# Zero products ahead of the first real products of a fused attention and feed-forward kernel: two plain ones, or eight groups on all, 32 rows or 32 columns of the array

## The edit

VectorE also clears a second tile `zr` (128 x 512, type f32r) before its first step, and TensorE waits for both clears. The two products of zeros become eight groups: `whole` is one f32r product of 512 columns on the whole array; `rows` is four f32r products of 256 columns and four of 128, each on 32 rows of the array, the four into four banks; `columns` is four f32 products of 256 columns, each on 32 columns of the array, into 32 partitions each of one bank. They are issued in the order whole, rows, whole, columns, whole, rows, columns, whole.

```diff
+        zr = sb("zr", [P, CW], F32R)
...
             v.memset(qy[:, 0, :], 0.0).then_inc(zeros_ready, 1)
+            v.memset(zr[:].bitcast(F32), 0.0).then_inc(zeros_ready, 1)
...
-            pe.wait_ge(zeros_ready, 1)
-            for n in WARM:
-                nc.tensor.matmul(psum[:, 7, 0:n], qy[:, 0, 0:P], qy[:, 0, 0:n], start=True, stop=True)
+            def whole():
+                nc.tensor.matmul(psum[:, 7, :], zr[:, 0:P], zr[:], start=True, stop=True)
+
+            def rows():
+                for n in (256, 128):
+                    for g in range(4):
+                        at = slice(32 * g, 32 * g + 32)
+                        nc.tensor.matmul(psum[:, g, 0:n], zr[at, 0:P], zr[at, 0:n], start=True, stop=True)
+
+            def columns():
+                for g in range(4):
+                    at = slice(32 * g, 32 * g + 32)
+                    nc.tensor.matmul(psum[at, 4, 0:256], qy[:, 0, 0:32], qy[:, 0, 0:256], start=True, stop=True)
+
+            pe.wait_ge(zeros_ready, 2)
+            for front in WARM:
+                {"whole": whole, "rows": rows, "columns": columns}[front]()
...
-WARM = (512, 384)
+WARM = ("whole", "rows", "whole", "columns", "whole", "rows", "columns", "whole")
```

## What the kernel has to compute

```python
q, k, v = (einsum(x, W) + b for W, b in ((Wq, bq), (Wk, bk), (Wv, bv)))
k = irfft(rfft(kk) * rfft(k)) + D1 * k          # causal convolution with a kernel of 256 lags
kv = k[:, :, None] * v[:, None]                 # 16 heads of 8 x 8
y = irfft(rfft(kv) * rfft(kernel)) + kv * D
y = (q * y).sum(axis=1)                         # back to 128 channels
x = layernorm(x + y @ Wo.T + bo)
h = silu(x @ w1 * s1) * (x @ w2 * s2)           # 512 wide
h = gelu(h @ h1 * t1); h = gelu(h @ h2 * t2)
x = layernorm(x + h @ w3 * s3)
```

## Baseline

| what | value |
|---|---|
| time, median of 2 runs (lowest to highest) | 174.87 us (174.52 to 175.21) |
| span of the profiled execution | 173.0 us |
| PE busy | 164.4 us (95%) |
| DVE busy | 125.0 us (72%) |
| ACT busy | 99.4 us (57%) |
| POOL busy | 79.8 us (46%) |
| PE busy from 16 to 24 us, from 24 to 30 us, from 30 to 40 us | 7.92, 5.29, 9.86 us |
| PE busy from 40 to 160 us | 119.70 us |
| load of `wqkv`: issued at, time to landing | 0.72 us, 3.8 us |
| load of `kd`: issued at, time to landing | 2.59 us, 5.5 us |
| chain of work that ended last: PE, POOL, DVE | 72%, 13%, 5% |

### One profiled run, no edit

One profiled execution on the slowest core, in us unless ns is written; L12 is line 12 of the kernel. 1 busy time (PEld: TensorE's weight loads), 2 busy tenths in 40 slices (PEclk: granted clock), 3 DMA queues, 4 the chain that ended last, 5 costly groups with the idle time before them and its releaser, 6 DMA issues.

```text
span 173.0 us, 2538 instructions
## 1 busy us (share of the span) xinstructions
PE 164.4 (95%) x790; PEld 132.8 (77%) x790; DVE 125.0 (72%) x258; ACT 99.4 (57%) x163; POOL 79.8 (46%) x88
## 2 busy tenths in 40 slices
PE   6999998999999999999999999999999999999960
PEld 2877575757988885888888888888888888899950
DVE  1349999999999997992537989672499975341651
ACT  2260699011125319646479975768999987773320
POOL 2008699999998994980201442203008610000221
PEclk9999999999999999999999999999999999999997
DMA  4999993010000000000000000000000100000021
GB/s 122 342 288 416 314 273 97 0 30 35 0 0 4 0 0 2 0 0 4 2 0 0 0 4 0 32 29 0 4 0 2 63 0 0 0 0 4 0 99 34
DMA packets 8271, 9.51 MB, mean 55 GB/s; under 512 B 896, under 2 KB 6336, under 8 KB 8256
## 3 DMA queue, kind: packets, MB, share of 16 engines
q1 hardware_dynamic: 7824, 8.86, 16.2%
q10 hardware_dynamic: 432, 0.45, 0.8%
HBM read 8.23 MB, written 1.07 MB: 54 GB/s over the span
## 4 chain that ended last, share of the span: by engine, by line
PE 72%; POOL 13%; DVE 5%; issue 5%; ACT 2%; POOLq 1%; DVEq 0%; ACTq 0%
PE psum L852 44%; PE psum L812 9%; PE psum L811 6%; POOL kv0a L426 5%; POOL xs_b L414 4%; POOL xs_a L414 3%; PE psum L888 2%; PE psum L903 2%; PE psum L828 2%; PE psum L777 1%; DVE prod_a L606 1%; DVE xs_a L606 1%; DVE tok L591 1%; PE psum L797 1%; PE psum L775 1%
## 5 line engine op out<-in xcount | busy, mean ns | idle before, releaser
L852 PE MATMUL psum<-hidden,wr 128*128 128x512 f32 (+1 forms) x312 | 67.6, 372 | 0.0
L852 PEld LDWEIGHTS psum<-hidden,wr 128*128 128x128 f32 x312 | 54.2, 189 | 9.7
L665 DVE TENSOR_TENSOR hidden<-ring,hidden 128x512 fp32r<-128x512 f32 x36 | 27.0, 764 | 23.3 <-ACT hidden L552 23.3
L532 ACT ACTIVATE ring<-psum,scales 128x512 f32<-128x512 f32 x44 | 29.8, 688 | 18.7 <-PE psum L852 18.3
L552 ACT ACTIVATE hidden<-ring 128x512 fp32r<-128x512 f32 x44 | 26.7, 630 | 2.7 <-DVE ring L659 2.2
L426 POOL TENSOR_TENSOR kv<-tok,k 128x512 f32<-128x512 f32 x16 | 16.7, 1070 | 19.1 <-PE psum L812 16.8
L625 DVE TENSOR_REDUCE y<-qy 128x64 f32<-128x512 f32 x32 | 20.7, 672 | 0.1
L616 DVE TENSOR_TENSOR qy<-psum,tok 128x512 f32<-128x512 f32 x32 | 20.8, 676 | 0.0
L432 POOL TENSOR_TENSOR hidden<-ring,hidden 128x512 fp32r<-128x512 f32 x8 | 11.9, 1487 | 18.7 <-ACT hidden L552 18.7
L392 POOL TENSOR_SCALAR rstd<-mv 128x4 f32<-128x4 f32 (+1 forms) x9 | 2.5, 276 | 36.3 <-DVE mv L698 29.9
L812 PE MATMUL psum<-kv,toep 128*128 128x256 f32 x64 | 19.0, 379 | 0.0
(11 more groups left out here) (92 smaller groups left out, 237.8 us busy)
## 6 DMA issues: line engine op xcount, KB each, us to landing
w<-in_w SPq DMA_DIRECT2D x4, 704.0 KB, 8.5
toep<-lags_out SPq DMA_DIRECT2D x8, 256.0 KB, 5.5
tok<-in_x SPq DMA_DIRECT2D x4, 256.0 KB, 2.9
xT<-in_xT SPq DMA_DIRECT2D x3, 256.0 KB, 6.1
out_x<-tok SPq DMA_DIRECT2D x3, 256.0 KB, 2.5
spec<-in_spec SPq DMA_DIRECT2D x1, 385.0 KB, 5.1
xT<-in_xT SPq DMA_DIRECT2D x2, 128.0 KB, 3.9
out_x<-tok SPq DMA_DIRECT2D x2, 128.0 KB, 2.5
```

The lines of the kernel that those rows point to most:

```text
L532: nc.scalar.activation(ring_of(b), src, func, scale=scale).then_inc(act_ready, 1)
L665: v.tensor_tensor(t[:, 1, b[2], :], ring_of(b), t[:, 0, b[2], :].bitcast(F32), ALU.subtract)\
L852: ins = nc.tensor.matmul(out, wt, xt, start=(i == 0), stop=(i == len(todo) - 1))
```

## On the chip

The kernel now needs 1.7% more time.

The changed kernel took 177.91 us (median of 2 runs, 177.56 to 178.26) against 174.87 us: ratio 1.0169, with a 95% interval from 1.0125 to 1.0212. Run again later in 4 runs, it took 177.77 us against 174.64 us, ratio 1.0200 (1.0168 to 1.0232). The first profiled execution has a span of 175.8 us (173.0 us before).

The account below looks back on a forecast made before the run. TensorE was taken to bound the kernel. Zeros ending near 9.0 us plus four fast `qkv` of 2.7 us start `spec` near 11.7 us, 3.1 us late with nothing regained: 178.0 us, range 175.8 to 181.0 us.

Parts of the forecast that it names:

- That TensorE sets the end and a late `spec` moves everything: Whole kernel: TensorE is busy 164.4 of 173.0 us, so a later `spec` moves nearly everything behind it by as much.
- That work ahead of `spec` can lose and hardly win: Before `spec`, which starts at 8.63 us: work there can lose time and hardly win any; faster by over 2% had chance 0.01.
- The floor of 8.5 us: Ahead of `spec`: the addition that it needs ends only at 8.50 us, so earlier work can hardly win time.
- The cost of a group on 32 columns: Zero products: 2.2 us slow and 1.1 us fast with partial overlap; without overlap 3.6 and 1.8 us.
- the prediction's condition for coming out no slower: Zero products: all four parts overlap fully, zeros end by 6 us, `qkv` meet the addition at 8.5 us, time stays 175.0 us.
- The cost of a group on 32 rows: Zero products: 1.3 us slow and 0.7 us fast with partial overlap; without overlap 3.0 and 1.5 us.
- The change of kind: Between zero groups of different kinds: some 0.1 us lost at each of seven changes.
- The clock's rise near 7.3 us, taken over from before,: TensorE at the start: the clock doubles near 7.3 us, so all four `qkv` run fast, 2.7 us.
- The sum of the zeros: All eight zero groups, from a start at about 1.95 us: they end near 9.0 us.

Follow-up runs that it names:

- the plain f32 zeros: Changed kernel with its eight groups replaced by plain f32 zero products on the whole array (512, 512, 512 and 384 columns): 176.27 us, ratio 1.0111.

## Review

### Why the prediction was right on the time and not in all its steps

The main cause of the slowdown is that the zero products end 3.4 us later than before, and that nothing behind them gives this back. The weights for the first real products land between 4.0 and 4.9 us in all ten profiles (issued at 0.72 us, 3.3 to 4.2 us to landing). Before, the zeros ended at 4.58 us; in the changed kernel they end at 8.01 us, and `spec`, the transform of the short convolution's kernel, starts 2.91 us late. Of the 3.43 us, 0.54 us come from the second clear, which moved the first zero product from 1.44 to 1.98 us. With the zeros left out the kernel took 175.24 us, with the first three groups alone (whole, rows, whole) 175.29 us, against 177.77 us with all eight and 174.64 us before: 2.5 of 3.1 us go with them, and the rest is about what the two products of before gained over none. In ten profiles of nine different kernels the span less the start of `spec` was 164.05 to 164.57 us.

- **That TensorE sets the end and a late `spec` moves everything** was right on the outcome: the chain's pieces are 2.88 us late at 13 us and still 2.88 us late at 168 us. The reason given, that TensorE is busy nearly all the time, is half of it. The chain that ended last runs from 14.7 to 40.9 us mostly over VectorE and GpSimd. It passes the delay on because those engines begin with `coef`, which ScalarE makes from `spec`. With fourteen whole products, twelve groups on 32 rows or seven on 32 columns the chain runs over TensorE and VectorE there instead, so the two ways are nearly equally long, and both begin behind `spec`.
- **That work ahead of `spec` can lose and hardly win** was borne out for these kernels: none was faster than the one before, and the most that zeros gained over none was 0.6 us. The floor of 8.5 us, when the small addition that `spec` needs was done, holds as the earliest time only. Before, two things came together there: the load of `kd` landed at 8.1 us (2.59 + 5.5), and VectorE's addition for `qkv 1` ended at 8.08 us. The small addition stands behind both, and moved from 8.21 to 11.01 us with the second.
- **The cost of a group on 32 columns** was the term most mis-sized. The prediction kept the two passes of each f32 product in line and gave 2.2 us at the slow clock; measured, it took 1.01 us, and 0.93 us with another such group beside it. Without overlap it was reckoned at 3.6 us: the four products overlap fully. That was the prediction's condition for coming out no slower, with zeros over by 6 us and a time of 175.0 us. The condition came true and the outcome did not. At the prices that the groups had among their like (0.43, 0.44 and 0.93 us), the eight would take 4.5 us and end near 6.4 us (an estimate from these three numbers); they ended at 8.01 us.
- **The cost of a group on 32 rows** was put at 1.3 us and measured at 0.62 us, 0.44 us among its like. Its weight loads do not stand in line: where twelve such groups ran, 96 loads with a mean of 325 ns took 5.2 us together.
- **The change of kind** was put at 0.1 us. Sorting the same eight groups saved 1.11 us over five changes, 0.22 us each, so the seven changes cost about 1.6 us of the 6.03 us (an estimate from that difference). This is what separates the 6.4 us from the 8.01 us. The Trainium skill, "TensorEngine Tiling (Array Packing)", Tiling Modes, says that changing the tiling mode drains TensorE while tiles of one mode run independently. This case's runs agree with the second half, with 0.93 us in place of 3.6 us, and fit the first, with 0.22 us. They do not isolate the drain: the last whole product took 0.59 us in place of 0.43 us ahead of `qkv 0`, which runs on the whole array too.
- **The clock's rise near 7.3 us, taken over from before,** failed. It came at 9.87 and 8.76 us in the two profiles of the changed kernel, so that all eight groups ran at 1.2 GHz, and so did the first 1.9 and 0.7 us of the `qkv` behind them. The prediction had the last groups and all four `qkv` at 2.4 GHz.
- **The sum of the zeros** came to 9.0 us only without the 0.1 us for each change. The prediction's own terms, with the changes in and the clock doubling at 7.3 us, add up to about 9.4 us, and the forecast to about 178.4 us.

That the total was right is luck: these errors cancel. Cheaper groups ended the zeros at 8.01 us instead of 9.0; the late clock made the four `qkv` 3.53 us instead of 2.7. So `spec` started at 11.54 us where 11.7 was foreseen, and the time was 177.91 us where 178.0 was. The parts by which it was reached were not right.

One rival account, which the prediction did not have, was that products on parts of the array keep the clock low by themselves. It falls: with groups on 32 columns alone the clock rose at 4.74 us, 2.8 us after the first of them, and with groups on 32 rows alone it rose during the groups in three of five runs (worked out from their spans). But the order counts. Alternating, the eight groups had the rise at 8.76 us or later in all six executions (two of them profiled, the others by their spans); sorted, the same products had it at 7.88 us in the profile, which is of an execution at the upper end of the spans (173.5 to 174.7 us). The sorted kernel was 1.7 us faster. Zeros that end 1.11 us earlier start `spec` 1.11 us earlier only if the clock's rise moves with them; at an unchanged rise behind them, half of it is lost again, since more of the `qkv` then runs at half speed (an estimate from the two levels). So between 0.6 and 1.1 us of the 1.7 us are the missing changes themselves, and the rest goes with the clock. Whether it is the gap at each change that holds the clock back was argued from this, and not isolated. Nor was the second clear tried by itself.

### What to carry to other kernels

Work put ahead of real work to keep an engine's clock up is free only until the first load lands: read that time from the trace, and size the filler to end there. Here two plain products that ended as the load landed were worth about 0.6 us (175.24 us without zeros, 174.64 us with the two), three groups that ended near 4.1 us, before the load, were worth nothing (175.29 us), and 3.1 us were lost by overrunning. If parts of the array are used, keep products of one kind together, since each change of kind costs and the clock seems to answer to it. And where a forecast total comes out right, compare its terms one by one: two that are off can hide each other. And when a delay is carried to the end, follow the chain and see which engines carry it: here it was not only the busiest one.

### What the runs showed of the hardware that was not expected

- Four f32 products of 256 columns, each on its own 32 columns of the array, overlap fully: 0.93 us at 1.2 GHz for four, eight MATMUL instructions, where 256 columns of a single f32 product need 0.85 us at that level.
- Between whole f32r products and products on parts of the array, each change costs 0.22 us at the slow clock; a whole product takes 0.72 us from start to start between others and 0.43 us among its like.
- The clock rises at different times in executions of one kernel: with the plain f32 zeros the spans of four runs fell into 173.5 to 173.8 and 175.0 to 175.1 us. A kernel that differs only in its first microseconds therefore needs several runs, and one profile shows only one of the cases.
- The page's clock row reads full before the first entry of the trace's record. The lower level at the start shows in durations alone (1.06 against 0.60 us).
